# FFN norm of the last two pairs from VectorE's statistics of transposed hidden values, with another order of the second input loads

## What was changed

- SyncE does the second loads in the order of pairs 1, 0, 2, 3.
- The eight hidden_squares of pairs 2 and 3 leave ScalarE. In their place VectorE does hidden_stats(p, c): two batch-norm statistics (512 values each) of the same PSUM tile, into the new stats_h.
- The norm of the hidden values of pairs 2 and 3 is then moments(("h", 1, 1), ("h", 1, 0)), from these statistics, in one chain ahead of moments(("g", 0, 1)), in place of moments(("g", 1, 0)) and moments(("g", 1, 1)), which needed the means from projected.
- TensorE does hidden_turned(2, 2), (2, 3) and (3, 3) ahead of projected(1, 0); five slots of the tail are others.
- For pairs 2 and 3 projected counts p_mm up after each bank (two rows), and final_sum waits bank by bank.
- final_stats(3) is split in halves: final_sum(3, 0), final_stats(3, 0), final_sum(3, 1), final_stats(3, 1).
- final_rows(3, 1) moves from VectorE to ScalarE's list, behind final_rows(1, 1).

```diff
-    ('g', 1, 2): 1, ('g', 1, 3): 3, ('p', 1, 0): 0, ('p', 1, 1): 1, ...
+    ('g', 1, 2): 1, ('g', 1, 3): 0, ('p', 1, 0): 2, ('p', 1, 1): 1, ...
-    ... ('g', 2, 0): 3, ('g', 2, 1): 2, ('g', 2, 2): 2,
-    ('g', 2, 3): 2, ('p', 2, 0): 3, ('p', 2, 1): 0, ...
+    ... ('g', 2, 0): 3, ('g', 2, 1): 2, ('g', 2, 2): 0,
+    ('g', 2, 3): 1, ('p', 2, 0): 3, ('p', 2, 1): 0, ...
-    ('p', 3, 0): 2, ('p', 3, 1): 0, ...
+    ('p', 3, 0): 2, ('p', 3, 1): 1, ...
...
+        stats_h = sb("stats_h", [P, 2, ROWS, 6])
...
-            for p in range(PAIRS):
+            for p in (1, 0, 2, 3):
                 input_again(p)
...
 # ScalarE
-            hidden_squares(3, 0)
-            hidden_squares(3, 1)
-            hidden_squares(3, 2)
-            hidden_squares(2, 0)
-            hidden_squares(2, 1)
             hidden_squares(1, 3)
-            hidden_squares(2, 2)
-            hidden_squares(2, 3)
-            hidden_squares(3, 3)
             final_rows(2, 0)
             final_rows(2, 1)
             final_rows(1, 0)
             final_rows(1, 1)
+            final_rows(3, 1)
...
 # VectorE
+            def hidden_stats(p, c):
+                dve.wait_ge(g_mm[p], c + 1)
+                for r in range(2):
+                    last = dve.bn_stats(stats_h[:, p % 2, 2 * c + r, :], tile[TAIL_SLOTS["g", p, c]][:, r * FF:(r + 1) * FF])
+                last.then_inc(squared[p], 1)
...
             def final_sum(p, u):
                 dve.wait_ge(x_cb[p], 1)
                 for z in range(HALF):
+                    if n == 1 and z % 2 == 0:
+                        dve.wait_ge(p_mm[q], 2 + 2 * u + z // 2 + 1)
...
             final_rows(0, 0)
+            hidden_stats(3, 0)
+            hidden_stats(3, 1)
+            hidden_stats(3, 2)
+            hidden_stats(2, 0)
+            hidden_stats(2, 1)
+            hidden_stats(2, 2)
+            hidden_stats(2, 3)
+            hidden_stats(3, 3)
+            moments(("h", 1, 1), ("h", 1, 0))
             moments(("g", 0, 1))
             final_sum(1, 0)
             final_sum(1, 1)
             final_rows(0, 1)
             final_stats(1)
-            moments(("g", 1, 0))
             final_sum(2, 0)
             final_sum(2, 1)
             final_stats(2)
             moments(("z", 1, 0), ("z", 0, 1))
-            moments(("g", 1, 1))
             final_sum(3, 0)
+            final_stats(3, 0)
             final_sum(3, 1)
-            final_stats(3)
+            final_stats(3, 1)
             moments(("z", 1, 1))
             final_rows(3, 0)
-            final_rows(3, 1)
...
 # TensorE, projected
+                    if p >= 2 and z % 2 == 1:
+                        mm.then_inc(p_mm[p % 2], 1)
+                if p < 2:
+                    mm.then_inc(p_mm[p % 2], 1)
...
             hidden_turned(2, 1)
+            hidden_turned(2, 2)
+            hidden_turned(2, 3)
+            hidden_turned(3, 3)
             projected(1, 0)
-            hidden_turned(2, 2)
             hidden_turned(1, 3)
             projected(1, 1)
             projected(2, 0)
-            hidden_turned(2, 3)
             projected(2, 1)
             projected(3, 0)
-            hidden_turned(3, 3)
             projected(3, 1)
```

More of the change, by code:

```diff
@@ L677, in norm_work @@
                 pair, rows = home(k, t, p), slice(0, ROWS) if u is None else slice(u * HALF, (u + 1) * HALF)
+                if k == "h":
+                    return moment["x"][p], 2 * MOMENT_STEPS, [value("g", pair, z) for z in range(NCOLS)]
                 steps = HIDDEN_STEPS if k == "g" else MOMENT_STEPS
@@ L682, in moments @@
             def moments(*norms):
+                width_of = {"1": P, "2": P, "x": P, "z": P, "g": 1, "h": FF}
                 work_of = {n: norm_work(*n) for n in norms}
@@ L702, in moments @@
                     else:
-                        even, odd, even2, odd2 = (stats[k][:, home(k, t, p), :, c] for c in (1, 4, 2, 5))
-                        dve.wait_ge(stats_ready[k][p], call_of(k, t) + 1)
+                        if k == "h":
+                            even, odd, even2, odd2 = (stats_h[:, p, :, c] for c in (1, 4, 2, 5))
+                            dve.wait_ge(squared[home(k, t, p)], FT)
+                        else:
+                            even, odd, even2, odd2 = (stats[k][:, home(k, t, p), :, c] for c in (1, 4, 2, 5))
+                            dve.wait_ge(stats_ready[k][p], call_of(k, t) + 1)
                         dve.tensor_tensor(a, even, odd, ALU.subtract).then_inc(done, 1)
@@ L715, in moments @@
                         dve.wait_ge(done, base - 2)
-                        dve.scalar_tensor_tensor(a, a, P / 4.0, a, ALU.mult, ALU.mult).then_inc(done, 1)
+                        dve.scalar_tensor_tensor(a, a, width_of[n[0]] / 4.0, a, ALU.mult, ALU.mult).then_inc(done, 1)
                 for n in norms:
@@ L723, in moments @@
                         eps = BLOCK_EPS if n[0] in "12" else OUTER_EPS
-                        dve.scalar_tensor_tensor(v, b, P * eps, a, ALU.add, ALU.add).then_inc(done, 1)
-                rsqrt_of([(w[0], w[1] + 2, w[2], 1.0 if n[0] == "g" else float(P) ** 0.5) for n, w in work_of.items()])
+                        dve.scalar_tensor_tensor(v, b, width_of[n[0]] * eps, a, ALU.add, ALU.add).then_inc(done, 1)
+                rsqrt_of([(w[0], w[1] + 2, w[2], float(width_of[n[0]]) ** 0.5) for n, w in work_of.items()])
                 for n in norms:
@@ L937, in final_sum, with final_stats @@
                 last.then_inc(z_sum[q], 1)
-            def final_stats(p):
+            def final_stats(p, u=None):
                 n, q = p // 2, p % 2
-                dve.wait_ge(z_sum[q], 2 * n + 2)
-                for r in range(ROWS):
+                dve.wait_ge(z_sum[q], 2 * n + 2 if u is None else 2 * n + u + 1)
+                for r in range(ROWS) if u is None else range(u * HALF, (u + 1) * HALF):
                     last = dve.bn_stats(stats["z"][:, p, r, :], y[:, row_cols(n, q, r)])
-                last.then_inc(stats_ready["z"][q], 1)
+                if u != 0:
+                    last.then_inc(stats_ready["z"][q], 1)
             def final_rows(p, half):
@@ L1318, in projected @@
                                        pw[:, j, :], start=(j == 0), stop=(j == FT - 1))
-                mm.then_inc(p_mm[p % 2], 1)
+                    if p >= 2 and z % 2 == 1:
+                        mm.then_inc(p_mm[p % 2], 1)
+                if p < 2:
+                    mm.then_inc(p_mm[p % 2], 1)
             pe.wait_ge(const_ready, 7)
```

## What the kernel has to compute

```
for i in range(4):
    ... attention, x = ln(a + x); h = gelu(x @ W1 + b1); f = gelu(h @ W2 + b2); x = ln(f + x)
x = layernorm(x_in + x)                       # norm "x" in the kernel
h = gelu(x @ tern(W_fc).T)                    # 128 -> 512 values per token
h = layernorm(h, over the 512) * ln_w + ln_b  # norm "g"
x = layernorm(x + h @ tern(W_proj).T)         # norm "z"
```

## The kernel as it stood

| | |
|---|---|
| median of 3 runs | 497.49 us (496.57 to 498.19) |
| profiled execution: its own time | 496.25 us |
| profiled execution: span | 494.5 us |
| mean granted TensorE clock | 0.977 |
| busy in the span: PE, DVE, ACT, POOL | 90%, 82%, 77%, 3% |

### Its profile

One profiled execution on the slowest core, in us unless ns is written; L12 is line 12 of the kernel. 1 busy time (PEld: TensorE's weight loads), 2 busy tenths in 40 slices (PEclk: granted clock), 3 DMA queues, 4 the chain that ended last, 5 costly groups with the idle time before them and its releaser, 6 DMA issues.

```text
span 494.5 us, 6587 instructions
## 1 busy us (share of the span) xinstructions
PE 446.0 (90%) x2074; PEld 311.1 (63%) x2074; DVE 405.1 (82%) x1421; ACT 379.6 (77%) x511; POOL 13.9 (3%) x19
## 2 busy tenths in 40 slices
PE   8688999999999999999899999999994998889980
PEld 6457566656664676557555756575663755879980
DVE  5989799959987998699869996999785679974487
ACT  3989877888989898988798979888882626869314
POOL 0000000000000000000000000000000023030000
PEclk9988999999999999999999999999997999999996
DMA  8100000000100000000000000000002011000003
GB/s 289 53 2 0 22 2 0 0 2 1 42 0 23 1 1 1 0 23 21 2 1 0 2 0 0 1 2 0 1 10 77 1 42 43 1 1 22 2 23 128
DMA packets 5362, 10.41 MB, mean 21 GB/s; under 512 B 848, under 2 KB 1872, under 8 KB 5328
## 3 DMA queue, kind: packets, MB, share of 16 engines
q1 hardware_dynamic: 5040, 9.47, 5.7%
q10 hardware_dynamic: 288, 0.52, 0.3%
HBM read 7.90 MB, written 2.10 MB: 20 GB/s over the span
## 4 chain that ended last, share of the span: by engine, by line
DVE 41%; PE 33%; ACT 18%; issue 6%; DMA 1%; POOL 0%; DVEq 0%; SPq 0%; ACTq 0%; POOLq 0%
DVE stats L766 7%; PE tile L1204 5%; PE tile L1200 5%; PE tile L1246 5%; PE tile L1201 5%; DVE nt L773 4%; PE tile L1317 4%; DVE y L907 3%; PE tile L1227 3%; ACT y L362 3%; ACT nt L396 3%; ACT y L367 2%; DVE y L912 2%; PE tile L1306 2%; DVE y L876 2%
## 5 line engine op out<-in xcount | busy, mean ns | idle before, releaser
L1227 PE MATMUL tile<-h,w 128*128 128x512 f32 x256 | 113.9, 595 | 0.9 <-ACT h L388 0.7
L1200 PE MATMUL tile<-xh,wh 128*128 128x512 f32 x224 | 99.1, 442 | 12.2 <-DVE y L920 6.5
L1201 PE MATMUL tile<-xh,wl 128*128 128x512 f32 x224 | 90.1, 402 | 0.0
L388 ACT ACTIVATE h<-tile,vec 128x1024 f32<-128x1024 f32 x64 | 71.0, 1117 | 22.8 <-PE tile L1204 22.1
L1227 PEld LDWEIGHTS tile<-h,w 128*128 128x128 f32 x256 | 47.4, 190 | 54.8 <-issue 51.7
L1204 PE MATMUL tile<-xl,wh 128*128 128x512 f32 x224 | 71.9, 402 | 0.7 <-DVE xl L795 0.4
L1200 PEld LDWEIGHTS tile<-xh,wh 128*128 128x128 f32 x224 | 43.6, 195 | 31.2 <-DVE y L920 6.8
L396 ACT ACTIVATE nt<-tile,work 128x128 f32<-128x128 f32 x140 | 50.6, 480 | 14.5 <-DVE work L730 14.5
L766 DVE BATCH_NORM_STATS2 stats<-tile 128x6 f32<-128x128 f32 x256 | 52.8, 279 | 0.0
L1204 PEld LDWEIGHTS tile<-xl,wh 128*128 128x128 f32 x224 | 42.1, 190 | 13.3 <-DVE xl L795 3.1
L1201 PEld LDWEIGHTS tile<-xh,wl 128*128 128x128 f32 x224 | 43.7, 195 | 9.3 <-issue 2.2
(11 more groups left out here) (176 smaller groups left out, 673.9 us busy)
## 6 DMA issues: line engine op xcount, KB each, us to landing
x<-x_t SPq DMA_DIRECT2D x7, 512.0 KB, 5.0
out_r<-x SPq DMA_DIRECT2D x8, 256.0 KB, 2.0
raw_u<-layers SPq DMA_DIRECT2D x4, 256.0 KB, 3.3
w<-layers SPq DMA_DIRECT2D x4, 256.0 KB, 3.4
raw_a<-layers SPq DMA_DIRECT2D x4, 192.0 KB, 2.9
x<-x_t ACTq DMA_DIRECT2D x2, 256.0 KB, 3.9
wo<-layers SPq DMA_DIRECT2D x4, 64.0 KB, 4.8
fc<-fc_t SPq DMA_DIRECT2D x1, 256.0 KB, 6.5
```

The costliest lines, as they stand in the source:

```text
L388: act.activation(h[:, p, j * PAIR:(j + 1) * PAIR], tile[slot_of(t, "h", p, j)][:, :], ACT.Gelu_apprx_tanh, bias=vector(t // 2, B1 + j)).th ...
L1200: pe.matmul(dst, wh[:, w0:w0 + P], xh[:, part(n, p, at)], start=True, stop=False)
L1201: pe.matmul(dst, wl[:, w0:w0 + P], xh[:, part(n, p, at)], start=False, stop=False)
L1227: mm = pe.matmul(dst, w2[:, (t - 1) // 2 % 2, j * P:(j + 1) * P], h[:, p, j * PAIR + at:j * PAIR + at + BANK], start=(j == 0), stop=(j == ...
```

## Timing with the edit

The edit saved 2.5% of the run time.

The changed kernel took 485.5 us as the median of 4 runs (483.69 to 486.18) against 497.84 before (4 runs), a ratio of 0.975 with a 95% interval of 0.9717 to 0.9783. The forecast was 484.1, in a range of 482.2 to 487.5. The profiled execution took 486.18 us with a span of 484.4, which is 3.2 more than the 481.15 of the sum.

The account below looks back on a forecast made before the run. TensorE was taken as the bound up to the tail, then VectorE and a store. Span 494.5 - 9.1 + 0.1 - 4.35 = 481.15, own time 1.75 more, 482.9, plus 1.24 for the median: 484.1 us, range 482.2 to 487.5.

Parts of the forecast that it names:

- the 481.15 of the sum: Forecast span of the whole kernel: 494.5 - 9.1 + 0.1 - 4.35 = 481.15 us.
- The order of the loads: TensorE's wait at 370.7 to 377.45 and half clock behind it go: 9.1 us, 6.7 waiting and 2.4 clock.
- GpSimd's shift at 354 to 355: The shift of pair 1 runs earlier, beside busy VectorE: costs 0.1 us, bounds 0 and 1.1.
- The tail: From the transposes of 449.79 to the end: 4.35 us less, with statistics of 512 values at 0.60 each.
- From 378 on ... I shift it rigidly: All work from 378 us up to the tail keeps its relative order and moves earlier as a whole.
- The median ... is 1.24 above the profiled execution: For the whole kernel, 1.24 us added to the forecast profiled time of 482.9, giving a median of 484.1.
- that the clock is not kept: Rival, 7%: the stall at 369 to 377 goes but two products behind it still run at 1.2 GHz; 486.5 us.
- that the statistics cost 0.82: Rival, 9%: in the tail each statistic of 512 values takes 0.82 us, delaying projected(1, 0) by 1.3; 485.4 us.
- that the tail gives nothing: Rival, 5%: VectorE's longer queue from 450 us on eats what the shorter end gives; 488.5 us.
- the order gives nothing: Rival, 4%: another wait replaces the stall at 369 to 377, most likely pair 0's load on VectorE; 493.2 us.
- that GpSimd's shift hits VectorE in full: Rival, 5%: near 355 us first_sum(7, 0), or a moment behind it, waits the whole shift, 1.0 more; 485.1 us.
- that VectorE becomes the bound: Rival, 2%: the tail's added statistics make the kernel slower; at 1.8 us each, 500.5 us.

Follow-up runs that it names:

- doubling: The changed kernel with each of the 16 statistics of 512 values taken twice, the first into a spare buffer: last stage 68.8 us in place of 61.9.

## Afterwards

### Why the prediction was right, by its own steps

**The order of the loads, 9.1.** Right in mechanism and size: 9.10 between landmarks. The match to the second digit is luck: against the two other profiles of before it is 8.3 and 8.4, as their stage was 0.8 and 0.7 us shorter with a clock that came back sooner behind the stall. The split into waiting and clock was right too: TensorE ran on at 2.4 GHz, and the five products took 7.15 (373.31 to 380.46), where I had taken 7.3. That VectorE and ScalarE are just in time is borne out: no wait stands on TensorE from 373.31 to 380.46, while ScalarE's rows end at 380.48 and VectorE's at 380.88, and TensorE's transposes of them start at 381.33. The margin is half a us rather than the 1 us of the prediction.

**GpSimd's shift at 354 to 355, 0.1.** It came at 356.75 to 357.87, beside statistics from PSUM, and the first sum at 357.80 took 1.21 against 1.20. Nothing measurable.

**The tail, 4.35.** Measured 4.45 (66.32 - 61.87). The statistics cost 0.605 for 0.60 forecast; VectorE's wait of 1.93 is the 1.9 that the forecast's times leave (464.0 to 465.9). TensorE's end, seen from the last norm "x", came at 51.9 in place of 52.6; the prediction's times had 52.1. From the same landmark, the double moments are over 1.9 us earlier (51.2 for 53.1), the work between them and the last rows is 2.2 shorter, the rows 0.5, and the stores 0.1 longer. The 2.2 are the "g" moments of pair 3 that left the path, 2.34 us, less 0.13: sums and statistics in halves take 4.00 us (473.70 to 477.70), where undivided they took 3.87 (483.58 to 487.45). In the kernel before:

```profile
483.58 2.16 DVE L935 SCALAR_TENSOR_TENSOR y<-tile,work_g,nt 128x128 f32<-128x128 f32 x8
```

So by these rows the halves of final_stats(3) bring nothing where VectorE is the bound; no run tried them alone. The prediction gave ScalarE 0.1 us of room at the end, and it was 0.16. The rows shared by two engines gave 0.3. The waits by bank cost nothing, as forecast, and bring nothing.

**"From 378 on ... I shift it rigidly"** is the step that failed, by 1.06 in the profile. The order of work did shift rigidly, TensorE's idling of 2.44 with it (2.54 now), but the clock behind this idling is not the same each time. I had weighed the clock only at the stall that goes, not at the idling that stays. That this has nothing to do with the change is shown by the two repeats of the kernel before, where the stage is 42.7.

**"The median ... is 1.24 above the profiled execution"** stands for the rest. The profiled execution was faster than each of the runs of before because of where its half-clock stretches fell, at the start and at 420. I carried the 1.24 over to the changed kernel without asking what it was made of. The profile of the changed kernel has the longest start of all, 2.39 more. Against the two other profiles of before (spans of 497.0 in the mean) its span is 12.6 shorter, and the forecast was 13.35. What is missing there is 0.8 in the start and 0.7 in the second stage, of which 0.6 came back in the third and 0.1 in the last.

So the 1.4 us by which the median of 485.5 lies above 484.1 have the size of these differences between profiles of one kernel, and no step of the change itself is off by as much.

The rivals: that the clock is not kept, no; that the statistics cost 0.82, no; that the tail gives nothing or the order gives nothing, no, each alone has its gain; that GpSimd's shift hits VectorE in full, no, it overlapped the first sum by 0.07 us; that VectorE becomes the bound, not at 0.6 for one, and doubling shows that it does at 1.2. Why the clock falls behind 2.5 us of idling in nine profiles and not in the tenth is left open; I only read the granted clock.

### What to carry to other kernels

A queue in order puts a transfer that could go early behind one that can't: for each wait of a queue, ask what stands behind it and when that was ready by itself. Moving work to an engine is free only up to the wait that it fills; read that wait (1.93 us here) before and after. And cut a profile into stages at landmarks that the change doesn't touch: without it, 3.45 us of the start and of the clock would have been put down to the edit. Take more than one profile of the kernel before, too: the one here was the fastest of three, and a match within 0.1 us against it is a match within 0.8 against the others.

### What the runs showed of the hardware

- GpSimd's operations of 1.1 and 2.4 us stopped VectorE's chain of moments until they ended (1.14 and 2.42 for pairs of instructions of 128x8 that else take 0.25); to run them beside rows from PSUM instead took 4.5 us off the median, a third of what the whole change had brought.
- Batch-norm statistics of 512 values from PSUM take 0.60 us, of 128 values 0.2.
- Behind 2.4 to 2.5 us of idling TensorE's clock was at 1.2 GHz in nine profiles of ten, at a cost of 1.1 to 1.7 us in the stage. 22 matmuls on constants in two waits of the start kept it at 2.4 GHz and gave 2.0 us.
- A matmul of 128x128 in full precision on constants takes 0.23 us from start to start (two entries of 0.115 in the trace).
